# The fourth score product of an attention turn moved directly behind the third

## What was changed

Within a window, `scores(w, 3)` is put directly behind `scores(w, 2)`; `values`, `weighted`, `split` and `maxima` follow it. Before, they stood between the two. In the list the order of a full window goes from S0 V0 S1 X0 S2 V1 M S3 X1 to S0 V0 S1 X0 S2 S3 V1 M X1 (S scores, V values, X shifted, M maxima). The loop is written out. The ring order goes from S0 S1 S2 M S3 to S0 S1 S2 S3 M, and with it the unit that each waits for. Where the steps of the second half of the layer (`tail_at`) fall into a window, those of slots 0, 2 and 3 move by the same rewriting: behind V0, behind V1, behind X1.

```diff
-            steps = []
-            for i in range(NU):
-                if i == 0 and w + 1 < PLACED:
-                    steps.append(("place_k", w + 1, 0))
-                if w < NW:
-                    steps.append(("scores", w, i))
-                steps += tail_at(0, w * NU + i - FIRST_TAIL)
-                if i == 1 and w + 1 < PLACED:
-                    steps.append(("place_q", w + 1, 0))
-                if i % 2 == 0 and 0 <= w - 3 < NW:
-                    steps.append(("values", w - 3, i // 2))
-                    if i == 2 and w - 3 == groups[group_of[w - 3]][-1]:
-                        steps.append(("weighted", group_of[w - 3], 0))
-                if i == 2 and 0 <= w - 1 < NW:
-                    steps += [("split", w - 1, 0), ("maxima", w - 1, 0)]
...
-                if i % 2 == 1 and 0 <= w - 2 < NW:
-                    steps.append(("shifted", w - 2, i // 2))
-                if i == 3 and 0 <= w - 1 < NW:
-                    steps.append(("beside", w - 1, 0))
...
+            def of(kind, turn, i):
+                return [(kind, turn, i)] if 0 <= turn < NW else []
...
+            steps = [("place_k", w + 1, 0)] if w + 1 < PLACED else []
+            steps += of("scores", w, 0) + of("values", w - 3, 0) + tail(0) + of("scores", w, 1) + tail(1)
+            steps += [("place_q", w + 1, 0)] if w + 1 < PLACED else []
+            steps += of("shifted", w - 2, 0) + of("scores", w, 2) + of("scores", w, 3) + of("values", w - 3, 1)
+            steps += [("weighted", group_of[w - 3], 0)] if ends_group else []
+            steps += tail(2) + of("split", w - 1, 0) + of("maxima", w - 1, 0)
...
+            steps += of("shifted", w - 2, 1) + tail(3) + of("beside", w - 1, 0)
```

More of the change, by code:

```diff
@@ L416, in attention_window @@
         def attention_window(w):
-            steps = []
-            for i in range(NU):
-                if i == 0 and w + 1 < PLACED:
-                    steps.append(("place_k", w + 1, 0))
-                if w < NW:
-                    steps.append(("scores", w, i))
-                steps += tail_at(0, w * NU + i - FIRST_TAIL)
-                if i == 1 and w + 1 < PLACED:
-                    steps.append(("place_q", w + 1, 0))
-                if i % 2 == 0 and 0 <= w - 3 < NW:
-                    steps.append(("values", w - 3, i // 2))
-                    if i == 2 and w - 3 == groups[group_of[w - 3]][-1]:
-                        steps.append(("weighted", group_of[w - 3], 0))
-                if i == 2 and 0 <= w - 1 < NW:
-                    steps += [("split", w - 1, 0), ("maxima", w - 1, 0)]
-                    if w >= 2 and w - 2 < WPARTS * NE:
-                        steps.append(("weights_low", (w - 2) // WPARTS, (w - 2) % WPARTS))
-                if i % 2 == 1 and 0 <= w - 2 < NW:
-                    steps.append(("shifted", w - 2, i // 2))
-                if i == 3 and 0 <= w - 1 < NW:
-                    steps.append(("beside", w - 1, 0))
[L439 to L442, removed]
@@ new lines, in of, with tail @@
+            def of(kind, turn, i):
+                return [(kind, turn, i)] if 0 <= turn < NW else []
+            def tail(i):
+                return tail_at(0, w * NU + i - FIRST_TAIL)
+            ends_group = 0 <= w - 3 < NW and w - 3 == groups[group_of[w - 3]][-1]
+            steps = [("place_k", w + 1, 0)] if w + 1 < PLACED else []
+            steps += of("scores", w, 0) + of("values", w - 3, 0) + tail(0) + of("scores", w, 1) + tail(1)
+            steps += [("place_q", w + 1, 0)] if w + 1 < PLACED else []
@@ new lines, in attention_window @@
+            steps += of("shifted", w - 2, 0) + of("scores", w, 2) + of("scores", w, 3) + of("values", w - 3, 1)
+            steps += [("weighted", group_of[w - 3], 0)] if ends_group else []
+            steps += tail(2) + of("split", w - 1, 0) + of("maxima", w - 1, 0)
+            steps += [("weights_low", (w - 2) // WPARTS, (w - 2) % WPARTS)] if 2 <= w <= NW and w - 2 < WPARTS * NE else []
+            steps += of("shifted", w - 2, 1) + tail(3) + of("beside", w - 1, 0)
+            steps += [("weights_high", w // WPARTS, 0)] if w % WPARTS == 1 and w // WPARTS < NE else []
@@ L443, in attention_window @@
+            steps += [("context", group_of[w - 3], 0)] if ends_group else []
             return steps
```

## The program it belongs to

```python
h = rmsnorm(X, norm1_w)
q, k, v = (h @ wq), (h @ wk), (h @ wv)           # 16 heads of 8
scores = jnp.einsum('bshd,bthd->bhst', q, k) * scale
attn = jax.nn.softmax(scores, axis=-1)           # over all 512 tokens
ctx = jnp.einsum('bhst,bthd->bshd', attn, v)
X = X + ctx @ wo
h2 = rmsnorm(X, norm2_w)                         # then router, top 2, experts
```

## The kernel as it stood

| what | value |
|---|---|
| time, median of 3 runs | 226.59 us (226.26 to 229.01) |
| profiled execution, its own time | 226.01 us |
| span of its slowest core (core 6) | 224.3 us |
| spans of the 8 cores | 219.7 to 224.3 us |
| PE busy | 201.4 us (90%) |
| DVE busy | 155.3 us (69%) |
| ACT busy | 94.5 us (42%) |
| POOL busy | 114.1 us (51%) |

### Its profile

The page is one execution under the profiler, slowest core; times in us unless marked ns, Lnnn a source line. Parts: engine busy times, 40 slices in busy tenths (PEclk is TensorE's granted clock), DMA queues, the critical chain, the costliest instruction groups (busy, mean ns, idle before and its releaser), DMA issues.

```text
span 224.3 us, 3720 instructions; the slowest of 8 cores (219.7 to 224.3 us)
## 1 busy us (share of the span) xinstructions
PE 201.4 (90%) x1303; PEld 132.2 (59%) x1303; DVE 155.3 (69%) x354; ACT 94.5 (42%) x181; POOL 114.1 (51%) x202
## 2 busy tenths in 40 slices
PE   7799799999999988598687999999885899999993
PEld 7653667444559877583422343433432699989992
DVE  4455578999459977315588989878798267873970
ACT  2053620010031104615545988777787754333320
POOL 1802059959949999104004776657556258450000
PEclk9857859999999999956999999999999999999999
DMA  5300000000000000020176271101110060003401
GB/s 120 95 0 0 3 1 0 0 1 0 3 0 0 0 0 3 0 94 1 57 201 97 77 230 47 49 10 42 47 38 13 8 182 3 0 3 81 108 3 45
DMA packets 10994, 9.32 MB, mean 42 GB/s; under 512 B 1328, under 2 KB 9408, under 8 KB 10976
## 3 DMA queue, kind: packets, MB, share of 16 engines
q1 hardware_dynamic: 10688, 8.69, 14.3%
q10 hardware_dynamic: 288, 0.39, 0.8%
HBM read 7.82 MB, written 1.26 MB: 41 GB/s over the span
## 4 chain that ended last, share of the span: by engine, by line
PE 61%; DVE 25%; ACT 5%; issue 5%; DMA 2%; POOL 1%; DVEq 0%; ACTq 0%; POOLq 0%
PE psum L1399 6%; PE psum L1582 5%; PE psum L1647 5%; PE psum L1542 5%; DVE sh L1071 4%; DVE sprod L1069 4%; PE psum L1348 3%; PE psum L1392 3%; PE psum L1611 3%; DVE negm L1149 3%; PE psum L1312 3%; PE psum L1613 3%; PE psum L1612 3%; PE psum L1567 2%; DVE tb L1028 2%
## 5 line engine op out<-in xcount | busy, mean ns | idle before, releaser
L1149 DVE TENSOR_REDUCE negm<-psum 128x1 f32<-128x512 f32 x64 | 41.3, 685 | 6.5 <-PE psum L1542 4.3
L862 ACT ACTIVATE ex<-psum 128x1024 f32<-128x1024 f32 x32 | 32.8, 1024 | 8.8 <-PE psum L1567 8.5
L1611 PE MATMUL psum<-h_hi,w_hi 128*128 128x256 f32 x72 | 25.8, 358 | 0.0
L1542 PE MATMUL psum<-ks,qs 64*128 64x512 bf16 x64 | 22.2, 384 | 0.8 <-DVE ks L1140 0.4
L1252 DVE TENSOR_TENSOR hid<-psum,ex 128x256 f32<-128x256 f32 x36 | 14.4, 420 | 11.4 <-ACT ex L900 11.0
L900 ACT ACTIVATE ex<-psum 128x256 f32<-128x256 f32 x36 | 13.4, 382 | 20.7 <-PE psum L1613 20.7
L1582 PE MATMUL psum<-ex,v_ext 128*32 128x256 f32 x256 | 20.4, 391 | 0.0
L1647 PE MATMUL psum<-hid,w_down 128*128 128x256 f32 x72 | 20.3, 380 | 0.0
L1613 PE MATMUL psum<-h_lo,w_hi 128*128 128x256 f32 x72 | 20.2, 280 | 0.0
L1612 PE MATMUL psum<-h_hi,w_lo 128*128 128x256 f32 x72 | 20.1, 280 | 0.0
L669 POOL TENSOR_TENSOR amp<-py,sh 128x1024 f32<-128x1024 f32 x7 | 17.6, 2548 | 3.2 <-ACT py L791 3.2
(11 more groups left out here) (259 smaller groups left out, 409.0 us busy)
## 6 DMA issues: line engine op xcount, KB each, us to landing
w_raw<-w_experts SPq DMA_DIRECT2D x9, 256.0 KB, 2.7
w_down<-w_experts SPq DMA_DIRECT2D x1, 1152.0 KB, 7.6
cb_first<-combine_rows SPq DMA_DIRECT2D x8, 128.0 KB, 3.2
ex<-combine_rows SPq DMA_DIRECT2D x8, 128.0 KB, 3.2
score_rows<-parts SPq DMA_DIRECT2D x2, 240.0 KB, 2.6
qs<-score_rows SPq DMA_DIRECT2D x2, 240.0 KB, 4.7
ks<-score_rows SPq DMA_DIRECT2D x2, 240.0 KB, 5.9
wmod_sb<-wmod ACTq DMA_DIRECT2D x1, 384.0 KB, 5.7
```

Of the source, the lines that this page charges most:

```text
L862: act.activation(ex[:, n % NX], psum[:, 3 + 2 * (n % 2):5 + 2 * (n % 2), :], ACT.Exp, scale=SCALE).then_inc(s_ex, 1)
L1149: dve.tensor_reduce(negm[:, w % 2, i // 2, i % 2:i % 2 + 1], ring_bank(u), AX, ALU.max, negate=True).then_inc(s_rel_dve, 1)
L1542: pe.matmul(dst, qs[head(g), p, tt * P:(tt + 1) * P], ks[head(g), p, :], start=True, stop=True, tile_position=(64 * g, 0)).then_inc(s_ring, 1)
L1611: pe.matmul(dst, w_hi[:, e, columns], rhs_hi, start=start, stop=False, skip_group_check=True)
```

## Forecast, written ahead of the run

VectorE's row maxima were taken to set the pace, with TensorE, ScalarE and the split-maxima loop about as long. The terms 0.6 - 0.4 - 0.4 + 0.5 = 0.3 us more gave 226.9 us, between 225.2 and 229.0.

## Timing with the edit

The edit cost 0.8% of the run time.

The changed kernel took 229.06 us (median of 20 runs) where the kernel before took 227.75 us beside it (20 runs); the ratio is 1.008, 95% interval 1.0041 to 1.0118, which is 1.8 us (0.9 to 2.7); the two medians are 1.3 us apart. It is a little slower. The kernel before alone had stood at 226.59 us when the prediction was made; 1.2 us of the distance to 229.06 is that difference of level and not the change.

A forecast was written before the change was run, and what follows sets the result against it.

The forecast's parts named there:

- four terms: Full windows 0.6 us lost and 0.4 won, turn 13 0.4 won, turn 14 0.5 lost: 0.3 us more.
- Row maxima set the pace, 0.68 us each: Full windows: VectorE's row maxima bound the kernel, seven in 4.76 us without a gap, a turn of four 2.72 us.
- 0.6 us lost and 0.4 won in the full windows: Later split maxima lose up to 0.1 us in some 12 windows, part hidden; VectorE's shorter waits for scores win 0.4.
- The mechanism forecast, split maxima coming back later to the shifted scores: Full windows: split maxima come one product later, at most 0.2 us, and their way back is short of slack.
- 0.4 us won in turn 13: Late windows: VectorE's 1.04 us wait for the fourth score product mostly goes, but the context behind hangs on TensorE.
- 0.5 us lost in turn 14 behind the logits: The fourth score product waits until VectorE has read the logits, 0.61 us idle, keeping the second values behind it.
- The way named for a slower kernel: Loop longer by 0.2 us in each of 13 windows, late wait 0.6: 3.2 us more, 229.8 us; over 2% slower 0.04.

## Looking back

### Why the prediction was wrong: the clock was not in its sum, and the waits came to the forecast total by luck

**The main cause.** The changed kernel is 1.8 us slower (ratio 1.008, 1.0041 to 1.0118), and most of it is TensorE's clock, not the waits. From the first row maximum to the last context reciprocal (VectorE's reciprocal of the softmax sums) the cores take 67.54 us in the mean against 65.67. Put together at a full clock, the waits make 0.35 us of these 1.87. The rest, 1.5 us, is a fall of the granted clock from 2.4 to 1.2 GHz late in the attention stage, on one core of eight before and on all eight after. On most cores it comes in window 17, where TensorE has waited over 2 us for VectorE to work out the router's combine weights; there the stretch from the first expert product to the last context reciprocal takes 5.43 us for 3.96. With two spare matmuls (work whose result nobody reads) put into TensorE's wait in window 14 and four into the one in window 17, the changed kernel kept its clock on all eight cores up to the last context reciprocal, its stretch was 65.99 us and its mean span 222.97 us against 224.22.

**The step that failed.** The forecast added up four terms, 0.6 - 0.4 - 0.4 + 0.5 = 0.3 us, all of them waits and gains at a full clock. It had no term for the clock, which means that it put it at nothing, without a reason. The runs showed 1.5 us in its place. The profile before already had the fall on one core: on core 7 the stretch from the first expert product to the last context reciprocal took 5.44 us where the other seven took 4.18.

**Why the clock falls after and not before.** Not because the wait got longer: it is 2.07 us after and 2.41 us before. It comes 0.9 to 1.0 us later behind the first row maximum. With the old order kept everywhere and all of it pushed back 1.2 us by three spare matmuls in window 6, the clock fell late on eight of eight cores as well, on six of them right behind the same 2.4 us wait, and the mean stretch grew by 2.7 us. With the new order in windows 0 to 12 only, 1.1 us of delay and the old late windows, it was eight of eight again. With the new order from window 13 on only, the wait came 0.25 us earlier than before, and the fall behind it stayed at one core of eight. So what counts is when the wait comes. The fall is not tied to the end of the wait: on the six cores of the changed kernel that have it in window 17 it began between 0.03 and 1.31 us behind that end. The Trainium skill, "TensorE: Matmul & The Clock Gate", section "What's actually happening", says that the gate judges activity on a beat of its own, which "doesn't reset when your kernel starts". The traces agree, by the spread of 0.03 to 1.31 us and by the delay of 1.2 us that was enough.

**The sum of waits, 0.3 us forecast.** 0.35 us measured, but by luck: its largest terms were off, in both directions, and they cancelled.

- *Row maxima set the pace, 0.68 us each.* This was misread. In the same kernel five row maxima in a row took 3.08 us, and after the change four took 2.48: VectorE can do one in 0.60 to 0.62. Where seven took 4.76 us, VectorE was waiting for TensorE's products in gaps of 0.04 to 0.12 us, too short for the profile to list. The row "seven in 4.76 us without a gap" was read as a busy engine.
- *0.6 us lost and 0.4 won in the full windows.* Mis-sized. With the new order in windows 0 to 12 alone, the stretches between the contexts grew by 0.14 + 0.24 + 0.70 = 1.08 us. The mechanism forecast, split maxima coming back later to the shifted scores, is not what the traces show. The earlier fourth product lets VectorE finish the row maxima of a turn sooner, and then it waits longer for the context, 0.54 us for 0.31 in the rows below and 0.55 for 0.30 at the next context. The values, whose sum the context needs, now stand one product further back; that this causes the longer wait is read from the rows, and no run took it away by itself. VectorE on core 2, the row maxima ahead of the second context reciprocal and the reciprocal with its wait, before and then after:

```profile
132.58 3.08 DVE L1149 TENSOR_REDUCE negm<-psum 128x1 f32<-128x512 f32 x5 [0.32 <-DVE ctx L1159]
135.84 4.76 DVE L1149 TENSOR_REDUCE negm<-psum 128x1 f32<-128x512 f32 x7 [0.17 <-PE psum L1542]
140.91 0.23 DVE L1157 RECIPROCAL rc<-psum 128x12 f32<-128x12 f32 x1 [0.31 <-PE psum L1591]
```

```profile
134.05 2.48 DVE L1141 TENSOR_REDUCE negm<-psum 128x1 f32<-128x512 f32 x4 [0.20 <-PE psum L1534]
136.71 1.89 DVE L1141 TENSOR_REDUCE negm<-psum 128x1 f32<-128x512 f32 x3 [0.18 <-PE psum L1534]
139.13 0.23 DVE L1149 RECIPROCAL rc<-psum 128x12 f32<-128x12 f32 x1 [0.54 <-PE psum L1583]
```

- *0.4 us won in turn 13, where VectorE waited 1.04 us for the fourth product.* Right in kind, too small in size: with the new order from window 13 on alone, the stretch that holds it was 0.58 us shorter and the next, to the reading of the logits, 0.28 us. 0.74 us of waiting for the context took the wait's place.
- *0.5 us lost in turn 14 behind the logits.* Right. The stretch from the reading of the logits to the first routing step grew from 4.31 to 4.73 us, and with window 14 alone put back it was 4.18, 0.55 less. TensorE waited 0.89 us ahead of the fourth product, for VectorE's reading of the logits, with the values held behind it (core 2):

```profile
160.70 0.39 PE L1534 MATMUL psum<-ks,qs 64*128 64x512 bf16 x1 [0.89 <-DVEq L1189]
161.02 0.64 PE L1574 MATMUL psum<-ex,v_ext 128*32 128x256 f32 x8
```

- *Left out.* In window 17 the last shifted scores now run ahead of the wait instead of behind it; the stretch up to the first expert product is 0.32 us shorter, and the next 0.22. The routing chain gave 0.21 back, and ahead of the first context reciprocal it was 0.04.

Together: 1.08 - 0.58 - 0.28 + 0.42 + 0.21 - 0.32 - 0.22 + 0.04 = 0.35 us.

**The range.** 225.2 to 229.0 us, and the time was 229.06. The forecast of 0.3 us was laid on 226.59 us, a median of three runs; over 20 runs beside the changed one the kernel before measured 227.75. So 1.2 of the 2.2 us missed are that, and the other 1.0 us is less than the 1.5 us that the clock took. The way named for a slower kernel, 3.2 us through a longer loop of split maxima, did not come about: the full windows lost 1.08 us, and by another wait.

### What to carry to other kernels

Where TensorE waits 2 us for another engine with much work for it behind the wait, the price of a delay ahead of it may not be the delay: here 1.2 us cost 2.7 us of the mean stretch and 2.2 of the mean span, because the clock fell on all cores where it had fallen on one. Compare the granted clock core by core in both traces before summing waits, and ask for each long wait whether a small shift could bring a fall; a few spare matmuls in the wait show at once what it costs. An engine that looks busy without a gap may still be paced by another: compare the spacing of its instructions with the closest that they reach anywhere in the trace. A page shows one core, and two pages may show cores that differ in their clock before the changed part is reached; compare waits on cores with the same history.

### What the hardware showed beyond that

In these traces an instruction of VectorE takes far longer where one of GpSimd began shortly ahead of it, and a shift of some tenths decides which of the two it is. The scaling of the norm ahead of the router takes two instructions of VectorE. Before, GpSimd's subtraction began 0.29 us behind the first of them; after, it began 0.02 us ahead (timeline, core 2, before and then after):

```profile
156.26 0.47 DVE L1176 TENSOR_SCALAR xr<-x,rstd_f 128x128 f32<-128x128 f32 x2
...
156.55 0.77 POOL L710 TENSOR_TENSOR w_lo<-w_raw,w_hi 128x256 fp32r<-128x256 f32 x1
```

```profile
154.89 0.73 POOL L702 TENSOR_TENSOR w_lo<-w_raw,w_hi 128x256 fp32r<-128x256 f32 x1
154.91 0.98 DVE L1168 TENSOR_SCALAR xr<-x,rstd_f 128x128 f32<-128x128 f32 x2
```

The two instructions, minimum, median and maximum in ns and first and last start, after and then before:

```profile
L1168 DVE TENSOR_SCALAR xr<-x,rstd_f x2: 275/530/785, 154.9 to 155.6; 128x128 f32<-128x128 f32 x2
```

```profile
L1176 DVE TENSOR_SCALAR xr<-x,rstd_f x2: 276/277/278, 156.3 to 156.4; 128x128 f32<-128x128 f32 x2
```

One of them took 785 ns for 275, and ended 0.08 us after GpSimd was through at 155.62 us. With the new order in windows 0 to 12 only the pair took 0.97 us too, for 0.47; this may be 0.5 of the 0.70 us lost there. For VectorE's subtraction `h_lo` it was the kernel before that lost: it took 0.69 us where GpSimd had begun 0.3 us ahead of it, and 0.41 after, where GpSimd began at the same moment and took 0.99 us for 0.72. The Trainium skill, "SBUF — State Buffer", section "Who interferes with whom", says that the two engines share a pair of ports, that VectorE contends for it in its two-port modes, and that whoever issues first then has the pair for its whole instruction while the other fully blocks. The rows agree for the 785 ns; in which mode VectorE's instruction ran they do not show. No run took the collision away by itself, so its 0.5 us and its share in the loss are read from rows and not tested.
